# Attention B: the squares of all sixteen tiles of a later head on GpSimd, in blocks of 3584 and 4096 columns

**Trace summary.** One profiled execution on the slowest core, in us unless ns is written; L12 is line 12 of the kernel. 1 busy time (PEld: TensorE's weight loads), 2 busy tenths in 40 slices (PEclk: granted clock), 3 DMA queues, 4 the chain that ended last, 5 costly groups with the idle time before them and its releaser, 6 DMA issues. The chain is left out here.

```text
span 2941.7 us, 29489 instructions; the slowest of 8 cores (2903.7 to 2941.7 us)
## 1 busy us (share of the span) xinstructions
PE 2181.2 (74%) x10276; PEld 770.6 (26%) x10276; DVE 2569.3 (87%) x3526; ACT 2370.8 (81%) x2074; POOL 941.6 (32%) x560
## 2 busy tenths in 40 slices
PE   5999998799857867667686676766767676676746
PEld 3222222445412222222222122222222222222213
DVE  4888888456779999999999999999999999999933
ACT  1467776402268999999999999999999999999990
POOL 1122223100110725426153352624527254261500
PEclk8689999878857888878888788888888888888887
DMA  3000000100110000000000000000000000000001
GB/s 90 14 15 18 18 15 10 46 1 22 46 41 11 1 11 7 5 11 0 11 1 11 11 1 11 1 11 11 1 11 1 11 9 3 11 1 0 1 1 42
DMA packets 28375, 39.67 MB, mean 13 GB/s; under 512 B 5893, under 2 KB 23237, under 8 KB 28229
## 3 DMA queue, kind: packets, MB, share of 16 engines
q1 hardware_dynamic: 28085, 37.69, 4.7%
q10 hardware_dynamic: 144, 0.10, 0.0%
HBM read 27.62 MB, written 9.96 MB: 13 GB/s over the span
## 5 line engine op out<-in xcount | busy, mean ns | idle before, releaser
L1837 POOL TENSOR_TENSOR ab_f<-ab_f 128x3072 f32<-128x3072 f32 (+2 forms) x150 | 794.8, 5307 | 1148.3 <-DVE ab_neg L1756 1148.3
L1750 DVE TENSOR_SCALAR ab_f<-ab_psC 128x1024 f32<-128x1024 f32 (+1 forms) x614 | 597.8, 1034 | 34.1 <-PE ab_psC L1668 18.2
L1766 DVE TENSOR_TENSOR ab_f<-ab_psC,ab_f 128x1024 f32<-128x1024 f32 (+1 forms) x615 | 590.8, 1034 | 5.4 <-PE ab_psC L1672 3.9
L1697 PE MATMUL ab_psX<-ab_f,ab_per_right 128*128 128x512 f32 x640 | 365.3, 654 | 290.9 <-ACT ab_f L1867 290.4
L1668 PE MATMUL ab_psC<-ab_qs,ab_ks 97*128 97x512 bf16 (+1 forms) x1024 | 408.4, 438 | 155.1 <-DVE ab_f L1750 108.2
L1668 PE MATMUL ab_psC<-X 97*128 97x512 bf16 (+1 forms) x1024 | 397.5, 425 | 133.3 <-DVE ab_f L1750 99.0
L1876 ACT ACTIVATE ab_f<-ab_f 128x2048 f32<-128x2048 f32 x256 | 491.8, 1921 | 1.0
L1853 ACT ACTIVATE ab_f<-ab_f 128x4096 f32<-128x4096 f32 x128 | 454.8, 3608 | 23.1 <-POOL ab_f L1837 22.3
L1885 ACT ACTIVATE ab_f<-ab_f 128x4096 f32<-128x4096 f32 x128 | 450.9, 3603 | 1.9 <-DVE ab_f L1766 1.7
L1672 PE MATMUL ab_psC<-ab_neg,ab_two 128*128 128x512 fp8e4 x1024 | 413.2, 404 | 0.0
L589 ACT ACTIVATE aa_pt<-aa_ps 128x512 f32<-128x512 f32 (+3 forms) x640 | 301.3, 541 | 120.1 <-PE aa_ps L616 117.7
(11 more groups left out here) (216 smaller groups left out, 2050.2 us busy)
## 6 DMA issues: line engine op xcount, KB each, us to landing
f_ew<-in_expert_w SPq DMA_DIRECT2D x4, 1024.0 KB
aa_q<-parts_a_q SPq DMA_DIRECT2D x32, 96.0 KB
aa_k<-parts_a_k SPq DMA_DIRECT2D x32, 96.0 KB
parts_b_q<-pb_part SPq DMA_DIRECT2D x24, 128.0 KB
parts_b_k<-pb_part SPq DMA_DIRECT2D x24, 128.0 KB
X<-in_x SPq DMA_DIRECT2D x4, 512.0 KB, 7.7
parts_a_q<-pa_part SPq DMA_DIRECT2D x24, 64.0 KB, 2.0
parts_a_k<-pa_part SPq DMA_DIRECT2D x24, 64.0 KB, 2.0
```

Source lines behind the costliest of these rows:

```text
L1697: nc.tensor.matmul(psX[k % 2][:], per_right[:], f[:, i, c:c + BANK], start=True, stop=False)
L1750: last = nc.vector.tensor_scalar(place_of(n)[:, a:b, :], cosine, CLIP, -CLIP, ALU.min, ALU.max)
L1766: last = nc.vector.tensor_tensor(place_of(n)[:, a:b, :], numerator, place_of(n)[:, a:b, :], ALU.mult)
L1837: nc.gpsimd.tensor_tensor(cols, cols, cols, ALU.mult).then_inc(squared, 1)
```

**Starting point.**

| | us |
|---|---|
| median of two runs | 2963.59 (2950.35 to 2976.83) |
| the profiled execution | 2943.57 |
| its span on the slowest core (of 2903.7 to 2941.7) | 2941.7 |
| VectorE busy | 2569.3 (87%) |
| ScalarE busy | 2370.8 (81%) |
| TensorE busy | 2181.2 (74%) |
| GpSimd busy | 941.6 (32%) |
| GpSimd's squares, 150 of them | 794.8 |

**Reference program.**

```python
q, k = l2norm(heads(q)), l2norm(heads(k))           # 16 heads of 16
cos = einsum('bhsd,bhtd->bhst', q, k)               # 2048 x 2048 a head
g_dist = arccos(clip(cos, -1 + EPS, 1 - EPS))
attn_score = (1.0 + g_dist) ** -3.2
n_r, n_c = sum(attn_score, -1), sum(attn_score, -2)
k_tilde = attn_score / n_r[..., :, None] / n_c[..., None, :]
probs = k_tilde / maximum(sum(k_tilde, -1, keepdims=True), 1e-12)
out = einsum('bhst,bhtd->bhsd', probs, v)
```

**Modification.** In heads 1 to 15 GpSimd squares all 16 tiles. A block behind a pair of signs is 3584 columns wide instead of 3072, and behind the last pair comes one block of 4096 more, instead of one of 4096 and one of 2048: nine operations a head instead of ten. ScalarE's square of tile 15 is gone, and its wait for that square with it; it takes the root of the last pair once GpSimd's ninth block is done. Head 0 is as before.

```diff
-            beside_clips, pair_cols = 3 * T // 2, 2 * T
+            beside_clips, pair_cols = 7 * T // 4, 2 * T
             early = [(k * beside_clips, (k + 1) * beside_clips) for k in range(PAIRS)]
-            by_pool = (NT - 1) * T
+            by_pool = NT * T
             squares = early + [(c, min(c + pair_cols, by_pool)) for c in range(PAIRS * beside_clips, by_pool, pair_cols)]
             squares_of = [next(k + 1 for k, (_, c1) in enumerate(squares) if c1 >= min((p + 1) * pair_cols, by_pool)) for p in range(PAIRS)]
...
                         def root_pair(head, p):
                             pair = flat(2 * p, 2 * p + 1)
-                            rest = pair if head == 0 else f[:, NT - 1, :] if p == PAIRS - 1 else None
-                            if rest is not None:
-
-                                act.wait_ge(neg_ready, head * NT + 2 * p + 2)
-                                nc.scalar.activation(rest, rest, ACT.Square).then_inc(self_squared, 1)
-
-                                act.wait_ge(self_squared, p + 1 if head == 0 else PAIRS + head)
-                            if head > 0:
+                            if head == 0:
+
+                                act.wait_ge(neg_ready, 2 * p + 2)
+                                nc.scalar.activation(pair, pair, ACT.Square).then_inc(self_squared, 1)
+
+                                act.wait_ge(self_squared, p + 1)
+                            else:
 
                                 act.wait_ge(squared, (head - 1) * len(squares) + squares_of[p])
                             nc.scalar.activation(pair, pair, ACT.Abs_reciprocal_sqrt, bias=1.0, scale=-1.0).then_inc(rooted, 1)
```

**Effect.** New time over old: 1.0275, so slower.

The changed kernel took 3026.64 us (median of 12 runs, 3022.72 to 3066.91), the kernel before 2947.82 us beside it (median of 10). The ratio is 1.0275, 95% interval 1.0251 to 1.0299: slower, by 81 us (0.0275 x 2947.82). In some executions of either kernel one die is granted a lower clock and takes longer, and the ratio leaves these out.

What follows compares the result with a forecast made beforehand. Two elementwise engines run almost without a gap in attention B's later heads, VectorE the tighter. Signs add 89 us, shorter waits return 22: 67 us more, from a base between profiled run and median, 3022 us (2985 to 3045).

Steps and rivals of the forecast that it cites:

- The longer block: GpSimd's square behind a pair of signs: 3584 columns should take 6.16 us, 0.85 us more than 3072 columns.
- The stretch of the sign is a wait: VectorE's sign waits until GpSimd's square ends; 0.85 us on 7 signs in each of 15 heads, 89 us.
- The clips and tangents do not mind GpSimd: Clips do not move; tangents read PSUM and should not mind the 4096 block after the last signs; no cost.
- What comes back: ScalarE reaches the powers 3 to 4 us earlier per head; VectorE's waits shrink by 15.9, perhaps 22 us in all.
- The other side: Outcomes other than slower by over 2% (57%): within 2% at 40%, faster by over 2% at 3%.
- a cause other than the overlap: Strongest rival: VectorE's signs take on nothing, ScalarE's shorter chain gives back 22 us, about 2940 us; no separate chance given.
- the stretch was a share of the overlap: Nearer rival: signs stretch in proportion, 0.37 of 0.51 us, costing 65 us less 22; within 2%, an outcome given 40%.

**Why the loss came as predicted, and which term was mis-sized.**

The forecast was slower, 3022 us within 2985 to 3045; measured 3026.64. The main cause of the loss is that VectorE's sign operation waits for GpSimd's square to end. A square of 3584 columns takes 6.16 us where one of 3072 took 5.31, the clips beside it do not stretch, and so all 0.85 us falls on the next sign: the 128 signs went from 335.6 to 425.2 us, 89.6 us, of which 81 reached the kernel's time.

**The longer block (forecast 6.16 us, 0.85 more).** Measured 6.160 us by the mean of 120.

**The stretch of the sign is a wait, 105 x 0.85 = 89 us.** Right: 89.6 us. Four widths of the block make a straight line with a corner, with no share of the overlap in it:

| block, columns | it takes, us | a sign behind it (median), us | all 128 signs, us | first to last sign against before, us |
|---|---|---|---|---|
| 2816 (256 of each 3072 left unsquared) | 4.88 | 2.29 | 295.0 | -40.5 |
| 3072 (before) | 5.31 | 2.66 | 335.6 | 0 |
| 3584 (the change) | 6.16 | 3.52 | 425.2 | +81.5 |
| 4096 | 7.01 | 4.37 | 500.4 | +174.9 |

From 3072 on, each 0.85 us of block is 0.85 us of sign, and below it the sign is as short as beside an idle GpSimd. With each sign cut in two, the first half took 2.45 us and the second 1.21. The Trainium skill states this: its page "SBUF — State Buffer", section "Who interferes with whom", says that VectorE and GpSimd share one pair of SBUF ports under an exclusive lock, and that where VectorE's operation needs both its pairs, whoever issues second "fully blocks". The trace agrees that the second one waits for the end of the first, and GpSimd was first in each case: its block had begun 4.6 to 4.8 us before the sign.

**It is the width, and neither the amount of GpSimd's work nor ScalarE's.** With the wider blocks alone and ScalarE still squaring tile 15, the ratio was 1.0282 (1.0264 to 1.0299), that of the whole change (1.0275). From first to last sign the two lost alike, 81.7 and 81.5 us. With all sixteen tiles on GpSimd in blocks of 3072 the signs were 336.1 us and the ratio 1.0104 (1.0064 to 1.0145).

**The clips and tangents do not mind GpSimd.** Right: four units of clips took 4.68 us beside a block, as in the first head, where GpSimd squares nothing. A tangent of 1024 columns had a median of 1.22 us beside GpSimd's last squares and of 1.21 us behind them (1765.4 to 1775.6 us and 1776 to 1797 us of the kernel before). The same page of the Trainium skill says that an operation of VectorE with at most one SBUF input, outside the modes that use two ports, does not contend; the clips fit that.

**What comes back: about 22 us. This step failed in size.** The prediction had ScalarE reach the powers 3 to 4 us earlier in each head, and VectorE's waits fall by the 15.9 us for ScalarE's second pair of powers and "a part of its waits for TensorE". ScalarE did get ahead: its last root of a head began 13.2 us after GpSimd's last run of blocks began (1799.74 to 1812.91), against 17.8 us, and so 4.6 us earlier, though its wait for GpSimd did not go but grew from 1.5 to 2.2 us a head. The 15.9 us did go too, but waits for the next cosines rose from 3.2 to 14.8 us, and all waits together fell by 4 us (36.4 to 32.4). The sum was 89 - 22 = 67 us; the kernel lost 81. That the forecast time lay only 5 us off is in part luck: its base, 3022 - 67 = 2955 us, was 7 us above the 2947.82 that the kernel before took beside it. Of the 81.5 us by which first to last sign grew, VectorE's busy time makes 86.7 (1872.7 to 1959.4) and its idle time takes 5.2 back (47.9 to 42.7).

Leaving out ScalarE's square alone, 28.4 us of its work, gained 8.8 us from first to last sign (whole kernel: ratio 1.0006, 0.9950 to 1.0063), with the waits for cosines at 11.4 us. Two things take ScalarE's lead away, and the traces show both: an order and a clock. TensorE takes its work in the order of the kernel: the products of the first pair stand ahead of the next matmuls into psX, where TensorE turns ScalarE's values to the angle, and of the next cosines, and they need values that VectorE scales only after its half angles. A ScalarE that is ahead finds TensorE stopped there. TensorE in the changed kernel, once a head, before and behind that stop:

```profile
1856.16 0.38 PE L1698 MATMUL ab_psX<-ab_neg,ab_minus_one 128*128 128x512 fp8e4 x1
1861.64 0.71 PE L1709 MATMUL ab_sums<-ab_f,ab_vst 128*32 128x128 f32 x12 [5.11 <-DVE ab_vst L1786]
...
1862.49 2.07 PE L1697 MATMUL ab_psX<-ab_f,ab_per_right 128*128 128x512 f32 x2
```

and the kernel before at the same place, where the idle time ahead of the products was 0.88 us:

```profile
1821.99 0.64 PE L1709 MATMUL ab_sums<-ab_f,ab_vst 128*32 128x128 f32 x16 [0.88 <-DVE ab_vst L1786]
1822.57 1.12 PE L1697 MATMUL ab_psX<-ab_f,ab_per_right 128*128 128x512 f32 x2
```

The same pair of matmuls takes 2.07 us instead of 1.12. The stretches of both, first the changed kernel (length, PE, PEld, DVE, ACT, POOL busy us, then the granted clock):

```profile
1861.60:1865.20 3.60, 3.56 (x20) 1.44 (x21) 2.42 (x3) 0.62 (x3) 0.00 (x0) 0.54 0.02 5
```

```profile
1822.00:1825.00 3.00, 2.43 (x21) 0.98 (x22) 2.31 (x3) 3.00 (x3) 0.00 (x0) 1.00 0.00 0
```

After 5.11 us without work TensorE was granted 0.54 of full speed, which is nearly all at 1.2 GHz, against 1.00, 2.4 GHz, after the short gap. It was so on these cores in all fourteen heads from the third on: 0.50 to 0.58 in the 3.6 us from the start of the products, against 1.00. Half speed itself is not new: in the 6 us ahead of this place the kernel before was granted 0.71 and the changed one 1.00. What is new is that it falls on the cosines that VectorE clips next, which stand behind those matmuls. The Trainium skill, "TensorE: Matmul & The Clock Gate", section "Why this matters for your kernels", warns that idle gaps between bursts of matmuls bring the slower clock back; this trace agrees, with gaps of 3.8 to 5.3 us. In the changed kernel TensorE waited 60.8 us for the scaled values, 13 times, where it had waited 7.2 us before (958 to 2730 us in both):

```profile
PE ab_sums L1709 <- DVE ab_vst L1786: 60.8, 13, 5.3
```

```profile
PE ab_sums L1709 <- DVE ab_vst L1786: 7.2, 9, 0.9
```

ScalarE's gain thus became its own idle time, 100.4 us of waiting for psX against 13.0 before.

No run changed the clock alone, but with ScalarE's square left out the heads of one execution differ in it, and that separates the clock from the stop. Two heads on core 3, each after the same 1.84 us without work ahead of the products, from the products on (columns as above):

```profile
1167.00:1170.60 3.60, 3.60 (x26) 1.61 (x27) 2.89 (x4) 3.60 (x5) 0.00 (x0) 1.00 0.00 0
1911.15:1914.75 3.60, 3.60 (x22) 1.75 (x23) 2.90 (x4) 3.60 (x5) 0.00 (x0) 0.71 0.02 5
```

At 1.00 VectorE waited for no cosines and the head took 123.44 us (first sign to first sign of the next); at 0.71 it waited 1.28 us and the head took 124.87, as long as before the edit (124.80). Over the same fourteen heads on all eight cores the 27 heads at 1.00 took 123.4 us without a wait for cosines, and the 85 at 0.53 to 0.71 took 124.0 to 124.9 us with waits of 0.7 to 1.3 us. So most of what the missing square gave was lost to the clock: at full clock the gain would have been 1.36 us a head (124.80 less 123.44), by estimate 19 us in fourteen heads, near the 22 predicted for the change. Of the change itself, whose fourteen heads were all at the slower clock, this is argued from the same waits and not shown by a run.

**The other side.** The prediction's rivals were that the sign's length had a cause other than the overlap, at 2940 us, and that the stretch was a share of the overlap, within 2%. Both fell with the table above and with the sign in two halves: a share of 0.37 in 0.51 us would have made the sign beside the widest block 3.9 us, and it took 4.37.

**What to carry to other kernels.**

Where GpSimd works beside VectorE, look for long VectorE operations from SBUF to SBUF, as the sign is here, that begin before GpSimd's one ends, and take the time by which they are longer than beside an idle GpSimd as a wait for its end: each microsecond of block is then one of VectorE. Size or place the blocks so that they end beside operations that read PSUM; 256 columns fewer in 3072 took 42 us off this kernel, with that work left undone. And before counting work taken off an engine as gain, ask what the in-order queue between it and the busy engine still waits for.

**What the runs showed of the hardware.**

The point at which the sign comes to stand lies about 0.14 us after its recorded start: overlaps of 0.26, 0.51, 1.36 and 2.22 us made it longer by 0.11, 0.37, 1.23 and 2.08 us. Tiny operations of VectorE within a block were not held: in the changed kernel reciprocals of 2 columns from SBUF took 0.15 to 0.16 us beside GpSimd and 0.15 to 0.17 us without it. TensorE's half speed after a gap of 5 us was the surprise: a wait that looked free, 13 times in the kernel, came back as waits of the engine that sets the time. The length of the gap did not settle it: with ScalarE's square left out, gaps of 1.84 us were followed by 1.00 in one head and by 0.71 in another.
